# A top-2 mixture-of-experts block: both expert results of a token side by side in memory, one load a group, four output buffers

## The edit

The row of a result becomes token*2 + k, so the results of one token are neighbours. Each group is loaded by one transfer, the first product goes straight into `fin`, the second is added in place, and `fin` has four buffers, made of z1 and z2. The wait for a buffer's store stands ahead of the first product.

```diff
-    results_t = results.rearrange("(k n p) c -> p k n c", k=K, p=P)
+    results_t = results.rearrange("(n p k) c -> p n k c", k=K, p=P)
...
-        yin = [y.rearrange("p k (j c) -> p k j c", c=C).bitcast(F32) for y in yin]
-        half = z1
-        fin = z2
+        yin = [y.rearrange("p k (j c) -> p (k j) c", c=C).bitcast(F32) for y in yin]
+        yin = [y.rearrange("p (j k) c -> p j k c", k=K) for y in yin]
+        fin = [z1[:, 0], z1[:, 1], z2[:, 0], z2[:, 1]]
...
-                for k in range(K):
-                    sp.dma_start(yin[slot][:, k], results_t[:, k, bass.ds(n * J, J), :]).then_inc(f_in[slot], 16)
+                sp.dma_start(yin[slot], results_t[:, bass.ds(n * J, J), :, :]).then_inc(f_in[slot], 16)
...
-            def store(n, par):
+            def store(n, slot):
                 act.wait_ge(s_f_made, n + 1)
-                act.dma_start(out_t[:, bass.ds(n * J, J), :], fin[:, par]).then_inc(f_out[par], 16)
+                act.dma_start(out_t[:, bass.ds(n * J, J), :], fin[slot]).then_inc(f_out[slot], 16)
...
             def combine(n, slot):
-                par = slot % 2
-                dve.wait_ge(f_in[slot], quad(n, slot, 16 * K) + 16 * K)
+                dve.wait_ge(f_in[slot], quad(n, slot, 16) + 16)
+                wait(dve, f_out[slot], quad(n, slot, 16))
                 for j in range(J):
-                    m = ev.scalar_tensor_tensor(half[:, par, j:j + 1], yin[slot][:, 0, j:j + 1],
+                    m = ev.scalar_tensor_tensor(fin[slot][:, j:j + 1], yin[slot][:, j, 0:1],
                                                 tile(gates, n, j)[:, 0, 0:1], tile(xres, n, j), ALU.mult, ALU.add)
                 m.then_inc(s_f_half, 1)
                 dve.wait_ge(s_f_half, n + 1)
-                wait(dve, f_out[par], pair(n, par, 16))
                 for j in range(J):
-                    m = ev.scalar_tensor_tensor(fin[:, par, j:j + 1], yin[slot][:, 1, j:j + 1],
-                                                tile(gates, n, j)[:, 0, 1:2], half[:, par, j:j + 1], ALU.mult, ALU.add)
+                    m = ev.scalar_tensor_tensor(fin[slot][:, j:j + 1], yin[slot][:, j, 1:2],
+                                                tile(gates, n, j)[:, 0, 1:2], fin[slot][:, j:j + 1],
+                                                ALU.mult, ALU.add)
                 m.then_inc(s_f_made, 1)
...
-            g.iota(token[:], [[N, K], [P, J]], base=0, channel_multiplier=1,
+            g.iota(token[:], [[1, K], [K * P, J]], base=0, channel_multiplier=K,
...
-                    g.tensor_scalar(token[:], token[:], float(G), None, ALU.add).then_inc(s_token_next, 1)
+                    g.tensor_scalar(token[:], token[:], float(K * G), None, ALU.add).then_inc(s_token_next, 1)
```

More of the change, by code:

```diff
@@ L312, in build @@
         s_f_out1 = sem("f_out1")
+        s_f_out2 = sem("f_out2")
+        s_f_out3 = sem("f_out3")
         x_in, sent = [s_x_in0, s_x_in1], [s_sent0, s_sent1]
@@ L316, in build @@
         res_out = [s_res_out0, s_res_out1, s_res_out2, s_res_out3]
-        f_in, f_out = [s_f_in0, s_f_in1, s_f_in2, s_f_in3], [s_f_out0, s_f_out1]
+        f_in, f_out = [s_f_in0, s_f_in1, s_f_in2, s_f_in3], [s_f_out0, s_f_out1, s_f_out2, s_f_out3]
         Y_BANKS = (4, 7)
@@ L799, in _ @@
             blocks(nc.scalar, experts)
-            def store(n, par):
+            def store(n, slot):
                 act.wait_ge(s_f_made, n + 1)
-                act.dma_start(out_t[:, bass.ds(n * J, J), :], fin[:, par]).then_inc(f_out[par], 16)
-            with nc.scalar.Fori(0, NG - 1, 2) as n:
-                store(n, 0)
-                store(n + 1, 1)
+                act.dma_start(out_t[:, bass.ds(n * J, J), :], fin[slot]).then_inc(f_out[slot], 16)
+            with nc.scalar.Fori(0, NG - 3, 4) as n:
+                for d in range(4):
+                    store(n + d, d)
             for q in f_out:
-                act.wait_ge(q, 16 * NG // 2)
+                act.wait_ge(q, 16 * NG // 4)
         @block.vector
```

## The computation

```python
x = x + attn @ Wo + bo
nx = _layer_norm(x, ln2_w, ln2_b)
noisy = nx @ Wr + br + noise * softplus(nx @ Wn + bn)
_, idx = top_k(noisy, 2)
router_out = softmax(where(topmask, noisy, NEG_INF))
non_skip = sigmoid(nx @ Wsk + bsk)[..., 0] <= 0.5
for e in range(E):
    fe = relu(nx @ W1[e] + b1[e]) @ W2[e] + b2[e]
    expert_out = expert_out + router_out[..., e:e + 1] * fe
final = where(non_skip[..., None], x + expert_out, x)
```

## Baseline

| | |
|---|---|
| median of 3 runs | 835.5 us |
| the profiled execution: time, span | 838.76 us, 836.8 us |
| busy in the span: PE, DVE, ACT, POOL | 72%, 71%, 58%, 50% |
| first load of the last stage issued | 744.82 us |
| first product of the last stage starts | 748.68 us |

### Its profile

The page is one execution under the profiler, slowest core; times in us unless marked ns, Lnnn a source line. Parts: engine busy times, 40 slices in busy tenths (PEclk is TensorE's granted clock), DMA queues, the critical chain, the costliest instruction groups (busy, mean ns, idle before and its releaser), DMA issues.

```text
span 836.8 us, 32038 instructions
## 1 busy us (share of the span) xinstructions
PE 600.3 (72%) x11268; PEld 469.4 (56%) x11268; DVE 591.1 (71%) x2270; ACT 487.7 (58%) x979; POOL 421.5 (50%) x479
## 2 busy tenths in 40 slices
PE   0567888899899899899875306999999999700000
PEld 0355767677677677677655305777777777600000
DVE  3365677788788788788766444777777888528887
ACT  2446676767767767767754405888888888500000
POOL 3000565766766676766745770566666666430000
PEclk9987999999999999999988656999999999965555
DMA  9763323223223233233534337666777766239997
GB/s 93 225 186 82 93 61 93 67 87 95 64 88 93 62 92 94 63 91 117 118 93 138 103 126 267 222 225 232 239 237 249 239 231 226 71 112 296 294 303 218
DMA packets 164172, 127.32 MB, mean 152 GB/s; under 512 B 38050, under 2 KB 142595, under 8 KB 164128
## 3 DMA queue, kind: packets, MB, share of 16 engines
q1 hardware_dynamic: 127264, 90.00, 36.7%
q10 hardware_dynamic: 24576, 20.98, 8.5%
q0 software_dynamic: 12288, 15.77, 5.8%
HBM read 73.86 MB, written 62.78 MB: 163 GB/s over the span
## 4 chain that ended last, share of the span: by engine, by line
PE 30%; DVE 19%; ACT 18%; issue 16%; DMA 7%; ACTq 3%; DVEq 3%; POOL 2%; SPq 1%; POOLq 0%
ACT z L683 7%; DMA out<-z 5%; PE ps L505 5%; DVE stats L836 5%; PE ps L633 3%; PE ps L634 3%; PE ps L635 3%; PE ps L645 3%; PE ps L646 3%; PE ps L647 3%; DVE moments L841 2%; DVE psum_row L906 2%; POOL expert_rows L1132 2%; ACT probs L738 2%; PE ps L543 2%
## 5 line engine op out<-in xcount | busy, mean ns | idle before, releaser
L1132 POOL DMA_INDIRECT expert_rows<-pay,rows_of x256 | 253.4, 990 | 210.9 <-ACT pay L760 92.0
L1144 POOL DMA_INDIRECT expert_results<-z,words x128 | 136.6, 1067 | 105.7 <-DVE z L1024 74.4
L1038 DVE TENSOR_TENSOR hlo<-h,hhi 128x512 fp32r<-128x512 f32 x128 | 89.8, 701 | 46.2 <-ACT hhi L794 45.1
L792 ACT ACTIVATE h<-ps,w1x 128x512 f32<-128x512 f32 x128 | 88.2, 689 | 35.4 <-PE ps L635 30.6
L683 ACT ACTIVATE z<-xres,shift,rstd 128x128 f32 (+1 forms) x256 | 102.0, 481 | 1.8 <-DVE shift L856 1.4
L794 ACT ACTIVATE hhi<-ps,w1x 128x512 fp32r<-128x512 f32 x128 | 87.1, 680 | 0.0
L555 PEld LDWEIGHTS ps<-pT,v_sb 32*32 32x32 f32 x4096 | 47.1, 106 | 45.6 <-issue 44.6
L555 PE MATMUL ps<-pT,v_sb 32*32 32x32 f32 x4096 | 56.9, 205 | 14.3 <-issue 5.3
L535 PE MATMUL ps<-kT,qT 32*32 32x32 f32 x4096 | 59.7, 202 | 8.7 <-issue 4.6
L699 ACT ACTIVATE log_var<-var_eps 128x8 f32<-128x8 f32 (+1 forms) x36 | 7.5, 208 | 99.2 <-DVE var_eps L845 80.4
L543 PE MATMUL ps<-hT,wq 128*128 128x512 f32 x64 | 40.5, 718 | 30.9 <-ACT hT L715 30.9
(11 more groups left out here) (150 smaller groups left out, 1392.2 us busy)
## 6 DMA issues: line engine op xcount, KB each, us to landing
w1x<-split_weights SPq DMA_DIRECT2D x33, 514.0 KB, 3.9
w2x<-split_weights SPq DMA_DIRECT2D x33, 512.5 KB, 4.8
expert_results<-zeros SPq DMA_DIRECT2D x32, 512.0 KB
pay<-expert_rows SPq DMA_DIRECT2D x33, 264.0 KB, 3.6
xres<-in_r_x SPq DMA_DIRECT2D x32, 256.0 KB, 2.9
split_weights<-w2x ACTq DMA_DIRECT2D x16, 512.0 KB
hhi<-expert_results SPq DMA_DIRECT2D x32, 256.0 KB, 3.8
hlo<-expert_results SPq DMA_DIRECT2D x32, 256.0 KB, 3.9
```

The lines of the kernel that those rows point to most:

```text
L792: nc.scalar.activation(h32[:, c % 2], ps[:, c, :], ACT.Relu, bias=b1_c).then_inc(s_h32_made, 1)
L1038: ev.tensor_tensor(hlo[:, c], h32[:, c % 2], hhi[:, c].bitcast(F32), ALU.subtract).then_inc(s_h_lo, 1)
L1132: g.indirect_dma_start(rows, bass.IndirectOffsetOnAxis(ap=rows_of[:, odd, k * J + j:k * J + j + 1], axis=0), pay[:, odd, k, j, :], None, b ...
L1144: g.indirect_dma_start(results, bass.IndirectOffsetOnAxis(ap=words[:, slot, j:j + 1], axis=0), yrow[slot][:, j, :], None, bounds_check=K * ...
```

## Forecast, written ahead of the run

The prediction took full DMA engines and VectorE's output waits to bound the last stage, about 92 us. Cheaper reads (6 us) and fewer issues (half a microsecond) made 6.5 us saved: 829 us, range 823 to 835.5 us.

## On the chip

The edit saved 1.2% of the run time.

| | before | after |
|---|---|---|
| median of 4 runs each | 836.36 us (834.1 to 838.07) | 826.31 us (824.3 to 828.65) |
| the profiled execution: time, span | 838.76 us, 836.8 us | 824.3 us, 822.6 us |
| first load of the last stage issued | 744.82 us | 740.53 us |
| from there to the end of the span | 92.0 us | 82.1 us |
| landing of a store, counted from its issue, median (max) | 3.6 us (4.8) | 5.7 us (6.4) |

The ratio is 0.9882, with a 95% interval of 0.9841 to 0.9924. The medians differ by 10.05 us, the last stage of the two profiled executions by 92.0 - 82.1 = 9.9 us. So, as far as these times show, the whole gain lies in that stage. That it began 4.3 us earlier in this one execution is counted as no part of it: the spans of the four runs after lie between 822.6 and 826.9 us.

What follows compares the result with a forecast made beforehand.

Steps and rivals of the forecast that it cites:

- The wait of 10.4 us for output buffers goes away: Last stage, VectorE: stores get two groups more to land, so the 3.1 + 7.3 = 10.4 us of output waits vanish.
- The DMA engines are full, so the wait comes back as waits for loads unless longer packets are cheaper: Last stage: DMA share 1.01 at 294 GB/s is the limit, so the 10.4 us would return as load waits.
- Reads of 1 KB save 6 us: Last stage's loads: at 20.9 GB/s an engine against 18.8, reads take 51 us of engine time instead of about 57.
- Half a microsecond for fewer issues before the first product: Lead-in of the last stage: fewer load issues give half a microsecond of the 6.5 us forecast.
- VectorE allows at most the 10.4 us: Last stage: VectorE's work, 73 us, is unchanged, which caps the gain at 10.4 us.
- The way to the other side, stores that only crowd the loads: Last stage: 1 KB packets no faster, earlier stores crowd loads, lead-in grows; end near 837 us. Chance of slower: 0.07.

## Review

### Why the prediction was right, and where its reasons were wrong

The forecast was 829 us, 823 to 835.5 us, faster; measured were 826.31 us against 836.36 us before, ratio 0.9882 (0.9841 to 0.9924). The main cause is the number of output buffers: with four instead of two, VectorE no longer waits for stores in the last stage (10.4 us before). With the four buffers and the sum in place alone, and the old rows and loads, the kernel took 825.48 us against 834.04 us, ratio 0.9885 (0.9856 to 0.9914): the whole gain. With the new rows and the one load alone it took 851.58 us, ratio 1.0213 (1.0185 to 1.024). The sum in place and the earlier place of the wait were not run apart from the buffers; a product takes as long with them (345 to 347 ns in the mean, 344 to 347 before), so what they save by themselves is not to be seen in the products.

*The wait of 10.4 us for output buffers goes away.* Right. With two buffers, a group's second product waited for the store of two groups before, and that store's flight, from issue to landing, was 41.6% of the chain of work that ended last in the stage. With four, the wait is gone from the trace and the stage is 92.0 - 82.1 = 9.9 us shorter. The stores even land later than before, after 5.7 us in the median instead of 3.6, but they have two groups more to do it.

*The DMA engines are full, so the wait comes back as waits for loads unless longer packets are cheaper.* This step failed. It read the profile's DMA share (the mean busy share of the 16 DMA engines) of 1.01 at 294 GB/s as the limit. With the four buffers alone the same rows of 512 B moved at 335 GB/s and a share of 1.12, and with most of the products left out at 345 GB/s and a share of 1.15. At 345 GB/s the 0.786 MB of a group of 512 tokens take 2.28 us, less than the 2.34 us that VectorE needs, so past the first product no load was waited for. In the kernel before, the transfers were not the limit; they went no faster because the loads waited for VectorE (36.3 us in all, 27 times), and VectorE for the stores.

*Reads of 1 KB save 6 us.* A real effect in the wrong place. The packet is cheaper, about as forecast: 48.6 ns against 54 ns for two of 512 B, and with most of the products left out the stage is 72.5 us instead of 77.8 us. But with all the products VectorE sets the pace, and the longer rows bring nothing. The forecast made up its 6.5 us mostly of this term, and came out 3.5 us short of the 10 us because it gave the buffers none of their own. So the time came near the forecast in part by luck: the term that the forecast counted was worth nothing here, and the gain came from the wait that it expected to return.

*Half a microsecond for fewer issues before the first product.* Not found: from the first load's issue to the first product it was 748.68 - 744.82 = 3.86 us before and 744.57 - 740.53 = 4.04 us after.

*VectorE allows at most the 10.4 us.* Right: the stage now stands on VectorE, at 2.34 us a group instead of 2.67, and the gain is near this cap.

*The way to the other side, stores that only crowd the loads.* The crowding that costs time goes the other way round: one load of 512 KB slows the store. With two output buffers one load of 1 KB rows costs 17.5 us (ratio 1.0213); two loads of the same rows cost nothing that the times can tell from noise (ratio 1.0006, 0.9979 to 1.0032); one load of 512 B rows costs 1.0% (0.67% to 1.27%). The four buffers hide it. With the four buffers alone the loads too land later, after 4.2 us in the median instead of 3.8 to 3.9, but no one waits for them.

In every run here the fastest store of 256 KB landed 2.3 us after its issue, and the median store after 3.6 us or more. The Trainium skill, page "DMA: Bandwidth & Descriptors", section "Anatomy of one DMA — SWDGE (gpsimd) path", gives a transfer a fixed part of about 2.0 us whatever its size, most of it the receipt that the write has landed. It states this for the software queue; by its fit, 2.0 us and the bytes at 436 GB/s, 256 KB would take about 2.6 us, an estimate. The stores here go by a hardware queue and the fastest of them were somewhat quicker than that; no run here splits a flight into its parts. What the runs do show is that a buffer that waited for its own store was held for 2.3 us or more each time.

### What to carry to other kernels

A ring of n buffers takes, for each group, the flight of the store plus the work that follows on the freed buffer, divided by n; compare that with the slowest engine's time a group before anything else. Here a flight on the chain of the kernel before took some 4.0 us, the second product 1.14 us, and some 0.3 us lay between landing, product and next issue: (4.0 + 1.14 + 0.3) / 2 = 2.7 us a group by estimate, and 2.67 us was measured. With four buffers the ring fell to about 2.1 us by estimate, below VectorE's 2.34. A DMA share near 1 in the profile is no proof that the transfers are the limit: ask which wait is last in the chain, and whether the one who asks for transfers is itself waiting. And a larger transfer that is cheaper by itself can hold up a small one that someone waits for. The longer rows would pay here only where the engine's work falls below the pace of the transfers: with most of the products left out a group took 2.28 us with rows of 512 B and 2.12 us with rows of 1 KB.

### What the runs showed of the hardware

- The DMA share of the profile goes past 1: 1.01 at 294 GB/s, 1.12 at 335 GB/s and 1.15 at 345 GB/s, all with rows of 512 B, loads and stores at once.
- Reading rows of 1 KB instead of 512 B, with stores of 512 B beside it, raised the rate from 345 to 371 GB/s when nothing else set the pace. The Trainium skill, page "DMA: Bandwidth & Descriptors", section "Specifications", puts the smallest transfer for full rate at 512 B; here 512 B was some 7% short of what longer reads allowed.
- One load of 512 KB issued beside a store of 256 KB let the store land after 5.1 us in the median (rows of 1 KB, engines' share 0.79); with two loads of 256 KB each it was 3.9 us. With rows of 512 B the median was 3.9 us under one load of 512 KB too, but flights of 5.0 to 5.3 us stood on the chain, and VectorE waited 20.7 us for stores instead of 10.4. Only the effect was shown, not how the queues bring it about.
